# A layer norm, linear and int-weight FFN kernel: x in quarters of 256 tokens, and a first pair of units made of wide products only

**Profiler page.** One profiled execution on the slowest core, in us unless ns is written; L12 is line 12 of the kernel. 1 busy time (PEld: TensorE's weight loads), 2 busy tenths in 40 slices (PEclk: granted clock), 3 DMA queues, 4 the chain that ended last, 5 costly groups with the idle time before them and its releaser, 6 DMA issues.

```text
span 3553.7 us, 55836 instructions; the slowest of 8 cores (3536.4 to 3553.7 us)
## 1 busy us (share of the span) xinstructions
PE 3462.8 (97%) x19464; PEld 1896.6 (53%) x19464; DVE 2034.0 (57%) x2890; ACT 361.1 (10%) x538; POOL 278.7 (8%) x492
## 2 busy tenths in 40 slices
PE   5699999999999999999999999999999999999999
PEld 1366666666666666666666654444444444444444
DVE  4766666666666666666666654434644454445443
ACT  3111111111111111111111110000000000000000
POOL 1000000000000000000000000000000000000000
PEclk9799999999999999999999999999999999999999
DMA  9356555555556656555555568877899889987885
GB/s 148 62 105 108 106 100 100 106 100 99 102 105 107 107 97 107 107 105 100 100 105 101 99 135 192 196 179 162 207 202 197 178 173 204 203 179 170 185 187 144
DMA packets 186753, 486.00 MB, mean 137 GB/s; under 512 B 16496, under 2 KB 52848, under 8 KB 180848
## 3 DMA queue, kind: packets, MB, share of 16 engines
q0 software_dynamic: 88704, 312.51, 53.4%
q1 hardware_dynamic: 64368, 109.09, 10.0%
q10 hardware_dynamic: 33408, 60.83, 4.9%
HBM read 709.90 MB, written 84.93 MB: 224 GB/s over the span
## 4 chain that ended last, share of the span: by engine, by line
PE 94%; DMA 4%; DVE 2%; issue 1%; DVEq 0%; POOL 0%; POOLq 0%; SPq 0%
PE ps L514 71%; PE ps L520 22%; DMA mem<-xf 2%; DMA mem<-dw 1%; DMA mem<-up 0%; DMA xsc<-mem 0%; DMA mem<-wt 0%; DVE mem L691 0%; DVE mem L944 0%; DVE mem L803 0%; DVE mem L1046 0%; DVE mem L717 0%; DVE mem L934 0%; DVE mem L867 0%; DVE mem L1075 0%
## 5 line engine op out<-in xcount | busy, mean ns | idle before, releaser
L514 PE MATMUL ps<-mem 128*128 128x512 f16 x12112 | 2681.8, 380 | 32.5 <-DVE mem L691 22.5
L514 PEld LDWEIGHTS ps<-mem 128*128 128x128 f16 x12112 | 1185.3, 98 | 1400.1 <-issue 50.2
L520 PE MATMUL ps<-mem 128*128 128x256 f16 x7224 | 856.9, 273 | 28.1 <-DVE mem L744 13.7
L520 PEld LDWEIGHTS ps<-mem 128*128 128x128 f16 x7224 | 699.9, 98 | 203.4 <-issue 53.4
L867 DVE TENSOR_TENSOR mem<-ps,mem 128x256 f32<-128x256 f32 x903 | 376.9, 422 | 423.0 <-PE ps L520 414.1
L691 DVE TENSOR_TENSOR mem<-mem 128x2048 f16<-128x2048 f16 (+2 forms) x150 | 177.7, 1185 | 78.8 <-DMA mem<-gp 47.7
L1075 DVE SCALAR_TENSOR_TENSOR mem<-ps,scl_sb,mem 128x512 f32<-128x512 f32 x144 | 108.0, 750 | 168.3 <-PE ps L514 166.3
L421 POOL DMA_DIRECT2D mem<-gp x172 | 91.1, 530 | 1358.7 <-PE ps L520 693.8
L706 DVE TENSOR_TENSOR mem<-mem 128x2048 f16<-128x2048 f16 (+2 forms) x150 | 177.4, 1183 | 10.7 <-DVE mem L691 10.5
L697 DVE TENSOR_TENSOR mem<-mem 128x2048 f16<-128x2048 f16 (+2 forms) x150 | 177.6, 1184 | 7.1 <-DVE mem L691 0.5
L1193 ACT ACTIVATE mem<-mem,scl_sb 128x512 f32<-128x512 f32 x172 | 124.2, 722 | 354.8 <-DVE mem L867 313.2
(11 more groups left out here) (59 smaller groups left out, 777.0 us busy)
## 6 DMA issues: line engine op xcount, KB each, us to landing
mem<-gp POOLq DMA_DIRECT2D x172, 512.0 KB, 5.4
mem<-up POOLq DMA_DIRECT2D x172, 512.0 KB, 6.7
mem<-dw POOLq DMA_DIRECT2D x64, 896.0 KB, 10.8
yac<-mem ACTq DMA_DIRECT2D x168, 256.0 KB, 8.2
mem<-yac SPq DMA_DIRECT2D x168, 256.0 KB, 8.2
mem<-wt POOLq DMA_DIRECT2D x32, 1024.0 KB, 11.0
mem<-dw POOLq DMA_DIRECT2D x32, 960.0 KB, 12.6
hfd<-mem SPq DMA_DIRECT2D x43, 512.0 KB, 3.3
```

Source lines behind the costliest of these rows:

```text
L514: i = t.matmul(out, lhs(k), form(k), start=(start and k == 0), stop=(k == n - 1), skip_group_check=True)
L520: i = t.matmul(out[:, 0:256], w[:, o + k * 128:o + (k + 1) * 128], x(k), start=(start and k == 0), stop=(k == 7), skip_group_check=True)
```

**Starting point.**

| | before |
|---|---|
| median of 3 runs | 3558.34 us (3555.98 to 4081.99) |
| profiled execution: time, span | 3555.22 us, 3553.7 us |
| PE busy | 3462.8 us, 97% |
| DVE busy | 2034.0 us, 57% |
| PE on the chain that ended last | 94% |

**Computes.**

```python
xn  = layernorm(x)                        # x: 8192 tokens x 4096, fp32
a   = xn @ weight.T + bias                # weight 4096 x 4096
g   = silu((xn @ gate_w.T) * gate_s)      # gate_w, up_w: 11008 x 4096, int32 holding -127..127
u   = (xn @ up_w.T) * up_s
y   = x + a + ((g * u) @ down_w.T) * down_s   # down_w: 4096 x 11008
```

**Patch.** x is also given in a second layout, `xq`, and is loaded in 16 transfers that are contiguous for each partition (8 KB), in four quarters of 256 tokens; up to six transfers are in flight instead of three, and the first pair's weights are queued behind the last ones of x. A form of x lies in SBUF as two chunks of 256 tokens with 16 k-tiles each; a wide product's right operand is thus two runs of 256 columns that are 4,096 elements apart. Statistics and normalization go by quarter. Units 0 and 1 use P1 to P7 wide, with no small products. The three sub-forms are made while the first and second pairs run.

```diff
-MM_FIRST = [(0, "P1"), (1, "P1"), (0, "A1"), (0, "A5"), (0, "A2"), (0, "P5"), (0, "A6"), (0, "A3"),
-            (0, "P6"), (1, "P5"), (0, "P7"), (0, "A7"), (1, "P6"), (0, "A4"), (1, "P7"), (0, "D1"),
-            (0, "D2"), (0, "D5"), (0, "D6"), (0, "B1"), (0, "D3"), (0, "D7"), (0, "B2"), (0, "D4")]
+MM_FIRST = [(0, "P1"), (1, "P1"), (0, "P2"), (0, "P5"), (0, "P6"), (1, "P2"), (0, "P7"), (1, "P5"),
+            (1, "P6"), (0, "P3"), (0, "P4"), (1, "P7"), (1, "P3"), (1, "P4")]
...
+    old = [(g - 2, "B5"), (g - 2, "B6"), (g - 2, "B3"), (g - 2, "B7"), (g - 2, "B4")] if g > 2 else []
...
+QUARTERS = [(0, 0), (1, 0), (0, 1), (1, 1)]
...
+    xq = nc.dram_tensor("xq", [4, 128, KT, 256], F32, kind="ExternalInput").ap()
...
-    def xg(f, k0, n):
-        return xform[:, (XSLOT[f] * KH + k0) * HT:(XSLOT[f] * KH + k0 + n) * HT]
+    def xc(f, ch):
+        o = XSLOT[f] * KH * HT + ch * 4096
+        return xform[:, o:o + 4096]
+
+    def xk(f, k):
+        o = XSLOT[f] * KH * HT
+        return xform[:, o:o + KH * HT].rearrange("p (c k n) -> p c k n", c=2, k=KH)[:, :, k, :]
...
-                    xg(f, gq * 4, 4).rearrange("p (k n) -> p k n", k=4),
-                    xf[r0:r0 + 512, th * HT:(th + 1) * HT].rearrange("(k p) n -> p k n", p=128),
-                ).then_inc(s_x[qi * 4 + gq], 16)
+                g.dma_start(qhalf(XQ[th, kh], i, ch),
+                            xq[2 * th + ch][:, k0:k0 + 8, :].rearrange("p k n -> p (k n)")
+                            ).then_inc(s_x[n], 16)
...
-            g.wait_ge(s_x[15], 16)
-            for u, t, h in ((0, 0, 0), (1, 0, 0), (0, 0, 1), (1, 0, 1), (0, 1, 0), (0, 1, 1), (1, 1, 0), (1, 1, 1)):
+                if n >= 6:
+                    g.wait_ge(s_x[n - 6], 16)
+                x_load(n)
+            for n, (u, t, h) in enumerate(((0, 0, 0), (1, 0, 0), (0, 0, 1), (0, 1, 0), (0, 1, 1),
+                                           (1, 0, 1), (1, 1, 0), (1, 1, 1))):
+                if n < 6:
+                    g.wait_ge(s_x[n + 10], 16)
                 q_load(u, t, h)
...
+                        out3 = out.rearrange("p (c n) -> p c n", c=2)
+                        for k in range(n):
+                            i = t.matmul(out3, lhs(k), xk(f, k), start=(start and k == 0),
+                                         stop=(k == n - 1), skip_group_check=True)
...
+            normalize(0)
+            normalize(1)
+            form_x5(0)
+            form_x6(0)
+            normalize(2)
+            normalize(3)
+            v.wait_ge(s_r, 4)
             sum1(0)
+            form_x5(1)
+            sum2(0)
+            form_x6(1)
+            sum3(0)
+            form_x7(0)
+            form_x7(1)
+            sum4(0)
+            add11(0)
             sum1(1)
+            form_x4(0)
             sum2(1)
+            add11(1)
+            form_x4(1)
             add22(0)
             sum3(1)
+            sum4(1)
+            sub_form1(F2)
+            add12(0)
             v.wait_ge(s_scl, 7)
             h11(0)
+            sub_form1(F4)
+            add22(1)
+            sum1(2)
             add12(1)
+            sum2(2)
+            sub_form1(F3)
+            sub_forms(F2)
```

More of the change, by code:

```diff
@@ L100 @@
 AD = {x: n + 1 for n, x in enumerate(AD_ORDER)}
+QUARTERS = [(0, 0), (1, 0), (0, 1), (1, 1)]
+XF_ORDER = [("F1", 0), ("F2", 0), ("F4", 0), ("F3", 0), ("F5", 0), ("F6", 0), ("F1", 1), ("F2", 1),
+            ("F4", 1), ("F3", 1), ("F5", 1), ("F6", 1), ("F7", 0), ("F7", 1), ("F4'", 0), ("F4'", 1)]
+XF = {x: n + 1 for n, x in enumerate(XF_ORDER)}
+XS_ORDER = ([(f, "e1") for f in ("F2", "F4", "F3")]
+            + [(f, p) for f in ("F2", "F3", "F4") for p in ("t1", "e0", "e2")])
+XS = {x: n + 1 for n, x in enumerate(XS_ORDER)}
 BLOCKS = ("11", "22", "21", "12")
@@ L333, in _ @@
             sy.dma_start(scl_sb[:, 0:3], scl).then_inc(s_cst, 16)
-            for i, f in enumerate((F2, F3, F4)):
-                sy.wait_ge(s_xf, (4, 10, 16)[i])
+            for i, f in ((0, F2), (1, F3), (2, F4)):
+                sy.wait_ge(s_xf, XF[(F4 + "'" if f == F4 else f), 1])
                 sy.dma_start(xsc[i], qhalf(f, 0, 1)).then_inc(s_spill[i], 16)
@@ L435, in _ @@
             for n in range(16):
[L436 to L440, removed]
-            g.wait_ge(s_x[15], 16)
-            for u, t, h in ((0, 0, 0), (1, 0, 0), (0, 0, 1), (1, 0, 1), (0, 1, 0), (0, 1, 1), (1, 1, 0), (1, 1, 1)):
-                q_load(u, t, h)
-            for u in range(2, NGU, 2):
+                if n >= 6:
[5 more added lines that the diff above has]
+                    g.wait_ge(s_x[n + 10], 16)
+                q_load(u, t, h)
+            g.wait_ge(s_mm, MM[0, "P1"])
+            g.wait_ge(s_sum, SM[0, "S2"])
+            g.wait_ge(s_sum, SM[0, "S3"])
+            q_load(2, 0, 0)
+            g.wait_ge(s_mm, MM[0, "P2"])
+            g.wait_ge(s_sum, SM[0, "S4"])
+            q_load(2, 0, 1)
+            g.wait_ge(s_mm, MM[0, "P7"])
+            q_load(2, 1, 0)
+            g.wait_ge(s_mm, MM[1, "P1"])
+            g.wait_ge(s_sum, SM[1, "S2"])
+            g.wait_ge(s_sum, SM[1, "S3"])
+            q_load(3, 0, 0)
+            g.wait_ge(s_mm, MM[0, "P4"])
+            q_load(2, 1, 1)
+            g.wait_ge(s_mm, MM[1, "P7"])
+            q_load(3, 1, 0)
+            g.wait_ge(s_mm, MM[1, "P2"])
+            g.wait_ge(s_sum, SM[1, "S4"])
+            q_load(3, 0, 1)
+            g.wait_ge(s_mm, MM[1, "P4"])
+            q_load(3, 1, 1)
+            for u in range(4, NGU, 2):
                 g.wait_ge(s_mm, MM[u - 2, "P1"])
@@ L489, in _ @@
             for n in range(16):
[L490 to L496, removed]
-                t.wait_ge(s_sq, n + 1)
[L498 to L502, removed]
+                th, ch = QUARTERS[n // 4]
+                kh, i = divmod(n % 4, 2)
+                f = XQ[th, kh]
+                bx, bq = (bank[6], bank[7]) if n // 4 % 2 == 0 else (bank[2], bank[5])
+                t.wait_ge(s_x[n], 16)
+                if n % 4 == 0 and n >= 8:
+                    t.wait_ge(s_row, 4 * (n // 4 - 1))
+                for k in range(8):
+                    t.matmul(bx[:, 0:256], ones[:, :], qhalf_k(f, i, ch, k),
+                             start=(n % 4 == 0 and k == 0), stop=(n % 4 == 3 and k == 7))
+                t.wait_ge(s_sq, n + 1)
+                for k in range(8):
+                    o = (n % 2) * 2048 + k * 256
+                    m = t.matmul(bq[:, 0:256], ones[:, :], sqb[:, o:o + 256],
+                                 start=(n % 4 == 0 and k == 0), stop=(n % 4 == 3 and k == 7))
+                m.then_inc(s_stat, 1)
             for u, p in MM_ORDER:
@@ L507, in _, with product @@
                 newx = u >= U_DN and (u - U_DN) % DTP == 0
[L509 to L515, removed]
+                def product(out, lhs, f, start):
+                    if u >= U_DN:
+                        for k in range(n):
+                            i = t.matmul(out, lhs(k), hg(c, f, k, 1), start=(start and k == 0),
+                                         stop=(k == n - 1), skip_group_check=True)
+                    else:
+                        out3 = out.rearrange("p (c n) -> p c n", c=2)
+                        for k in range(n):
+                            i = t.matmul(out3, lhs(k), xk(f, k), start=(start and k == 0),
+                                         stop=(k == n - 1), skip_group_check=True)
                     i.then_inc(s_mm, 1)
@@ L530, in _ @@
                     ext = lambda i: (lambda k: xe(f, i)[:, k * 256:(k + 1) * 256])
-                    first = u == 0
-                    xf0 = {"A": 3, "B": 9, "D": 15}[x]
-                    xs0 = {"A": 0, "B": 5, "D": 9}[x]
+                    first = u == 2
                     if p[1] == "1":
@@ L550, in _ @@
                         t.wait_ge(s_sum, SM[u, x + "s1"])
-                        if x == "A" and not first:
-                            t.wait_ge(s_add, AD[u - 2, "B3"])
+                        if x == "A":
+                            t.wait_ge(s_add, AD[0, "11"] if first else AD[u - 2, "B3"])
                         if x == "D":
@@ L556, in _ @@
                             t.wait_ge(s_add, AD[u, "D3"])
[L557 to L563, removed]
+                        if first:
+                            t.wait_ge(s_xs, XS[f, "t1"])
+                        small(DB, w1, 0, raw(0, 1), True)
                     if p[1] == "2":
-                        if x == "A" and not first:
-                            t.wait_ge(s_add, AD[u - 2, "B2"])
+                        if x == "A":
+                            t.wait_ge(s_add, AD[1, "11"] if first else AD[u - 2, "B2"])
                         if x == "D":
@@ L577, in _ @@
                         if first:
[L578 to L582, removed]
+                            t.wait_ge(s_xs, XS[f, "e0"])
+                        small(cb, wg, 0, ext(0), False)
                     if p[1] == "3":
@@ L614, in _ @@
```

(225 more changed lines are left out.)

147 lines of the change are left out of this document (49 added, 98 removed).

**Estimate beforehand.** TensorE was taken to bound the kernel nearly everywhere (3462.8 of 3553.7 us) except the start, set by x transfers, VectorE and a store. Start 166.3 less 120 less 3 us gave 43 us gain: 3515 us, range 3499 to 3534.

**Effect.** The kernel now needs 1.4% less time.

| | before | after |
|---|---|---|
| median | about 3557 us | 3507.9 us |
| ratio after / before | | 0.9862, 95% interval 0.9848 to 0.9876 |
| profiled execution: time, span | 3555.22 us, 3553.7 us | 3508.51 us, 3507.0 us |
| spans of the eight cores | 3536.4 to 3553.7 us | 3497.0 to 3507.0 us |
| PE busy | 3462.8 us, 97% | 3455.8 us, 99% |

What follows compares the result with a forecast made beforehand.

Steps and rivals of the forecast that it cites:

- the last term of the sum: Around the second pair: sub-forms of x, now made in VectorE's slack there, may stall it 3 us.
- P5: First pair: P5 starts near 79.3 us, after the bottom weights, one sum (1.22 us) and one form of x (2.29 us).
- the low clock: First pair's wide products: 3 us added for a clock still low after idling, giving 120 us.
- the forecast 43 us: Gain at the start of the kernel: 166.3 - 120 - 3 = 43 us.
- The start to beat: Old kernel: second pair's first wide product at 161.9 us plus five owed small products of 0.87 us, 166.3 us.
- x would land at 58 us as before: Start: last x lands at 58.2 us, 16 transfers of 512 KB at 3.5 us each; contiguity given nothing.
- The fifth weight transfer: Start: unit 0's bottom weights, fifth in the queue, land near 58.2 + 5 x 3.5 = 75.7 us.
- Eleven wide products: First pair from P5's start: 79.3 + 11 x 3.45 = 117.2 us, before the clock's 3 us.
- The block stores no longer gate: Start: sub-block stores of x, 15.44 us on the old chain, no longer gate anything.
- The danger: First 102 units' wide products: 17 ns more on each 216 ns matmul would lose 124 us, about 3,640 us.
- within 2%: Whole kernel: time within 2% of before, chance 0.91; faster by over 2% 0.04, slower by over 2% 0.05.

**Where the prediction held, and the step that failed.**

The main cause of the measured 49 us: in the kernel before, TensorE's steady work began only at 162 us on the slower cores, because VectorE had to work through a long fixed list (normalization, forms, small sums, sub-forms, with two waits in it) between the first pair's products. Now it begins at 77.5 us, bounded by the arrival of weights, and goes on without a gap through the second pair; the same run of six small products deep in the second pair moved from 201.8 to 153.4 us.

**The step that failed** is the last term of the sum: 3 us for TensorE waiting in the second pair, while VectorE makes the sub-forms of x there. The runs showed 0.1 us in its place (0.12 us on the slowest core, and no longer gap of TensorE in that pair on any core): the sub-forms fitted into VectorE's slack. Two terms were smaller misses the same way: P5 (the first product that needs the first unit's bottom weights) began 1.8 us earlier than forecast, and the low clock cost 2.5 us, not 3. Together they take the gain from the forecast 43 us to the 48.4 us by which that run of small products moved. The mechanism held; the sum was too cautious by 5 us.

- *The start to beat was 166.3 us* (second pair's first product at 161.9 us plus five small products still owed). Right for the cores that set the time. On four other cores that product began at 151.6 to 154.4 us, which the prediction did not look at.
- *x would land at 58 us as before, contiguous pieces being worth nothing.* The landing was right (57.1 us); the reason was not. It took 128 to 133 GB/s as the rate of transfers in long pieces, from two stretches in which the DMA engines were not full (shares 0.94 and 0.75); in the full stretch between them (share 1.02) the same transfers moved 160 GB/s, as the row at the end of this list shows. With three in flight, the last x landed at 55.8 us with contiguous pieces and 58.2 us with pieces of 2 KB. And quarters of 256 tokens cut from the old layout, in pieces of 1 KB, took 3559.6 us, all of the gain lost: transfers then went one at a time. Of the shapes that were tried, the new layout is the one that makes quarters pay. The prediction did not see this.
- *The fifth weight transfer at 75.7 us, P5 at 79.3 us.* Measured 73.8 and 77.5 us. The sum let the weights follow x without a pause; that took the new queue. Putting back the old one (three in flight, weights behind all of x) brought these weights at 83.5 us and cost 9 us.
- *Eleven wide products and 3 us for the clock, 120 us.* Measured 117.9 us, with 2.5 us lost to the clock.
- *The block stores no longer gate.* Right, but the chain's 15.44 us overstated them: leaving out that store alone gave the old kernel 3 to 4 us in two of three runs; moving the small sum that waited for weights gave 9.6 us, both together 17.8 us.
- *The danger, slower wide matmuls on two separate runs of x, 3640 us.* It did not happen: 380 ns mean and 3.45 us for sixteen in both forms.
- *The chances.* 0.91 on "within 2%" matches the 1.4%, but reads as a forecast of no change, while the sum was a gain of 43 us, far outside the 0.1% by which most runs differ. The sum was the better statement.

The kernel before, 70 to 80 us (last three figures: granted clock, DMA share, GB/s):

```profile
70.00:80.00 10.00, 9.27 (x49) 4.73 (x47) 3.37 (x6) 0.00 (x0) 0.00 (x0) 0.88 1.02 160
```

How the 49 us divide: a kernel with the wide first pair and late sub-forms, but x by halves in the old shape, took 3519.5 us (one run), about 32 us less than before; quarters with their contiguous transfers and deeper queue gave the other 17. The queue's 9 us lie within these 17, but the parts need not add up, as the kernel by halves let two weight transfers go ahead of the last x. Of the 32, the old kernel gains 17.8 by losing its two waits alone. The 14 that remain are put down to the small products, their sums and the sub-forms that left the first pair; that is by subtraction, no run did it alone.

**What to carry to other kernels.**

At the start of a kernel, read VectorE's fixed order against the times at which data lands: one instruction ahead of its data holds up all the work behind it that is ready. Cheaper arithmetic with more preparation (the small products) can be worth less than plain products while the engine that prepares is the limit (here 14 us, by subtraction). The length of a DMA on the chain is not what its removal gives: take the idle time of the engine that waits, on all cores, and ask what ends next.

**What the runs showed of the hardware.**

- Transfers issued by GpSimd with 1,038 packets each hardly overlapped: one every 6 to 8 us, and 63% of the 16 engines' time over the first 60 us, where transfers of 528 or 143 packets filled the engines with three in flight.
- In the kernel before, the same store of 512 KB kept VectorE waiting 7.5 to 8.0 us on four cores and 0 to 1.5 us on the other four, in one execution, and the spans followed (3547 to 3554 and 3536 to 3538 us). With the small sum moved, it was the same four cores again (8.1 to 9.2 us, against 0 to 3.5 us).
- In the changed kernel, the first matmuls of 512 columns after 7 us without work stood 0.43 us apart, and sixteen took 3.45 us (0.216 us each) once the granted clock was 1.0. Their weight loads, core 6 (start us, us):

```profile
79.12 0.15 PEld L550 LDWEIGHTS ps<-mem 128*128 128x128 f16 x1 [0.28 <-issue]
79.55 0.15 PEld L550 LDWEIGHTS ps<-mem 128*128 128x128 f16 x1 [0.28 <-issue]
```

  The Trainium skill, "TensorE: Matmul & The Clock Gate", section "Wait — 56ns, not 53.3ns?", states 426.7 ns and 215.7 ns from start to start for 512 columns at 1.2 and 2.4 GHz; the trace agrees (430 and 216 ns). A right operand in two runs of 256 columns, 4,096 elements apart, changed nothing in it.
